# Wide attention with heads on row halves, sums per query, and values of three tiles in a row

**Profile.** The page is one execution under the profiler, slowest core; times in us unless marked ns, Lnnn a source line. Parts: engine busy times, 40 slices in busy tenths (PEclk is TensorE's granted clock), DMA queues, the critical chain, the costliest instruction groups (busy, mean ns, idle before and its releaser), DMA issues. The chain is left out here.

```text
span 1717.7 us, 22022 instructions
## 1 busy us (share of the span) xinstructions
PE 1452.5 (85%) x6801; PEld 877.0 (51%) x6801; DVE 1070.5 (62%) x1682; ACT 692.5 (40%) x912; POOL 754.6 (44%) x340
## 2 busy tenths in 40 slices
PE   3958999999999999999999999988997666688008
PEld 2834545555455455555455555545765545467008
DVE  5244565565665665665655656654687698576875
ACT  4412333333334333333333333325454433348654
POOL 2014566565665665665655656652100332102450
PEclk9968999999999999999999999997998888889558
DMA  3452223223213213213222222213101100000001
GB/s 134 192 130 57 51 58 74 53 52 88 51 40 89 50 40 89 50 44 85 57 51 71 68 52 59 57 38 122 44 1 34 52 1 1 1 0 0 0 0 50
DMA packets 77680, 93.82 MB, mean 55 GB/s; under 512 B 16064, under 2 KB 48172, under 8 KB 77638
## 3 DMA queue, kind: packets, MB, share of 16 engines
q1 hardware_dynamic: 77638, 93.28, 20.4%
HBM read 26.47 MB, written 11.12 MB: 22 GB/s over the span
## 5 line engine op out<-in xcount | busy, mean ns | idle before, releaser
L622 POOL TENSOR_TENSOR att_acc<-att_acc,att_probs 128x1024 f32<-128x1024 f32 (+1 forms) x224 | 542.3, 2421 | 228.8 <-ACT att_probs L671 157.9
L723 DVE TENSOR_REDUCE att_mx<-att_side 128x1 f32<-128x512 f32 x528 | 339.9, 680 | 138.8 <-PE att_side L833 138.8
L671 ACT ACTIVATE att_probs<-att_sc 128x1024 f32<-128x1024 f32 x256 | 259.0, 1024 | 356.2 <-PE att_sc L863 352.3
L863 PE MATMUL att_sc<-att_q,att_k 128*128 128x512 f32 (+1 forms) x1152 | 325.9, 409 | 2.9 <-DMA att_q<-att_maxrow 2.9
L871 PE MATMUL att_po<-att_probs,att_v 128*64 128x512 f32 (+1 forms) x1152 | 310.7, 618 | 0.0
L863 PEld LDWEIGHTS att_sc<-att_q,att_k 128*128 128x128 f32 (+1 forms) x1152 | 203.6, 185 | 95.0 <-issue 29.2
L833 PE MATMUL att_side<-att_k,att_q 128*128 128x512 f32 x528 | 204.1, 435 | 34.2 <-DMA att_q<-att_stage 18.0
L833 PEld LDWEIGHTS att_side<-att_k,att_q 128*128 128x128 f32 x528 | 97.2, 191 | 156.9 <-DVE att_mx L723 77.4
L617 POOL TENSOR_TENSOR att_acc<-att_probs 128x1024 f32<-128x1024 f32 x32 | 76.0, 2376 | 203.4 <-ACT att_probs L671 203.4
L753 DVE RECIPROCAL att_o_inv<-att_side 128x128 f32<-128x128 f32 x132 | 116.1, 922 | 31.5 <-PE att_side L849 31.5
L746 DVE TENSOR_TENSOR att_stage<-att_side,att_stage 128x512 fp32r<-128x512 f32 (+1 forms) x85 | 51.1, 601 | 129.5 <-ACT att_stage L647 129.5
(11 more groups left out here) (303 smaller groups left out, 2292.0 us busy)
## 6 DMA issues: line engine op xcount, KB each, us to landing
att_k<-att_stage SPq DMA_DIRECT2D x204, 128.0 KB, 2.3
att_q<-att_stage SPq DMA_DIRECT2D x68, 256.0 KB, 3.9
att_q<-att_stage SPq DMA_DIRECT2D x68, 128.0 KB, 3.7
v_scratch<-val_vs SPq DMA_DIRECT2D x16, 512.0 KB
att_v<-v_scratch SPq DMA_DIRECT2D x16, 512.0 KB
moe_raw<-w_upT SPq DMA_DIRECT2D x2, 1408.0 KB
res_x<-x SPq DMA_DIRECT2D x4, 512.0 KB, 6.0
moe_raw<-w_downT SPq DMA_DIRECT2D x2, 1024.0 KB
```

The costliest lines, as they stand in the source:

```text
L622: nc.gpsimd.tensor_tensor(a[0:rows, :, :], a[0:rows, :, :], slot[0:rows, :, :], ALU.add).then_inc(acc_done, 1)
L671: nc.scalar.activation(dst, src, ACT.Exp).then_inc(exp_done, 1)
L723: nc.vector.tensor_reduce(mx[:, i // 2, i % 2:i % 2 + 1], bank[:, :], AX.X, ALU.max).then_inc(side_done, 1)
L863: last = pe.matmul(dst[0:rows, h, :], kk[j // 2][h][:, t * P:t * P + rows], qq[j % 2][h][:, :], start=(m == 0), stop=(m == 1))
```

**Starting point.**

| what | value |
|---|---|
| median of 3 runs | 1717.3 us |
| the profiled execution | 1719.72 us, span 1717.7 us |
| PE (TensorE matmul) busy | 1452.5 us, 85% of the span |
| DVE (VectorE) busy | 1070.5 us, 62% |
| POOL (GpSimd) busy | 754.6 us, 44% |
| ACT (ScalarE) busy | 692.5 us, 40% |
| 600 to 900 us: PE, DVE, POOL, ACT busy | 294.47, 181.81, 184.91, 109.08 of 300 us |
| granted TensorE clock, 600 to 900 us | 1.00 |
| weight load of 128x128 (PEld), mean of one | 185 to 193 ns |

**Task.**

```python
xn, ln_lat = layer_norm(x, g1, b1), layer_norm(latents, g2, b2)
...
k, v = jnp.split(jnp.concatenate([xn, ln_lat], axis=1) @ Wkv, 2, axis=-1)
...
weight = jnp.einsum('bhld,bhnd->bhln', q * scale, k * scale)
weight = jnp.where(full_mask[:, None, None, :], weight, neg)
weight = jax.nn.softmax(weight.astype(jnp.float32), axis=-1)
out = jnp.einsum('bhln,bhnd->bhld', weight, v)
return out.transpose(0, 2, 1, 3).reshape(b, l, heads * dim_head) @ Wout
```

**Change tried.** The two heads of a pair stay where the projection leaves them, on the two halves of the 128 rows. Scores, maxima and outputs become matmuls over 64 rows, head after head on alternate halves; the layout DMAs go. A head's scores take four matmuls in place of two. The sums are made per query (eight one-column matmuls, one reciprocal of 8 columns), and the division moves into VectorE's addition of the output, which then goes head by head. The masked context rows are replaced by a copy of a valid row ahead of the loop, so that the maxima need no mask. The low part of the weights is made by GpSimd in the phase before. The order of a unit is new: three stretches, each with scores and maxima first and the values of three tiles at its end.

```diff
+        def _(pool):
+            pool.wait_ge(wqk_in, 16 * 4)
+            for s in range(2):
+                nc.gpsimd.tensor_copy(whigh[:, :, s, :], wraw[:, :, s, :]).then_inc(qk_high, 1)
+                pool.wait_ge(qk_high, s + 1)
+                nc.gpsimd.tensor_tensor(wrest[:, :, s, :], wraw[:, :, s, :], f32(whigh[:, :, s, :]), ALU.subtract)
...
-def side_jobs(j):
+SIDE = ("max", "cmax", "q", "k", "turn", "sum", "out")
+PAIRED = ("max", "cmax", "out")
+def unit_order(j):
     m = [("max", i) for i in range(16)]
-    k = [("k", i) for i in range(3)]
-    c0, c1, out0, out1 = ("cmax", 0), ("cmax", 1), ("out", 0), ("out", 1)
-    q, turn, total = ("q", (j + 2) % UNITS), ("turn", 0), ("sum", 0)
-    if j % 2 == 0:
-        return [(m[0:2], m[2:3]), (m[3:5], [k[0]]), (m[5:7], [total]), (m[7:8], []), (m[8:9], [k[1], m[9]]),
-                (m[10:12], [m[12], k[2]]), (m[13:16], [c0, c1]), ([turn, q], []), ([out0], [out1])]
-    return [(m[0:2], m[2:3]), (m[3:5], m[5:6]), (m[6:7], [total]), (m[7:8], []), (m[8:9], m[9:11]),
-            (m[11:13], m[13:14]), (m[14:16] + [c0], [c1]), ([turn, q], []), ([out0], [out1])]
-def attention_phase(nc, wraw, par_in, wout, mask, mask_cols, yh, yl, ctx_h, ctx_l, v_dram, x, ident):
-    steps = [side_jobs(j) for j in range(UNITS)]
-    plan = [[before + after for before, after in unit] for unit in steps]
-    flat = [job for unit in plan for step in unit for job in step]
+    s, v = [("s", t) for t in range(NKT)], [("v", t) for t in range(NKT)]
+    k = [("k", i) for i in range(3)] if j % 2 == 0 else []
+    out = [("out", i) for i in range(4)]
+    first = [s[0], *m[0:2], s[1], *m[2:4], s[2], *m[4:6], s[3], *m[6:8], *k[0:1], ("sum", 0), *v[0:3]]
+    second = [s[4], *m[8:10], s[5], *out[0:2], s[6], *m[10:12], *k[1:3], *v[3:6]]
+    third = [s[7], *m[12:14], *out[2:4], s[8], *m[14:16], ("cmax", 0), ("cmax", 1), ("q", (j + 2) % UNITS), ("turn", 0),
+             *v[6:9]]
+    return first + second + third
...
-        q12 = [[al.sb(f"q{s}{h}", [P, 2, TB], F32R) for h in range(2)] for s in range(2)]
-        q1, q2 = ([[t[:, n, :] for t in slot] for slot in q12] for n in range(2))
-        k1 = [[al.sb(f"k1{s}{h}", [P, KW], F32R) for h in range(2)] for s in range(2)]
-        k2 = [[al.sb(f"k2{s}{h}", [P, KW], F32R) for h in range(2)] for s in range(2)]
+        qh, ql, qm = ([al.sb(f"{n}{s}", [P, TB], F32R) for s in range(2)] for n in ("qh", "ql", "qm"))
+        kh, kl = ([al.sb(f"{n}{s}", [P, KW], F32R) for s in range(2)] for n in ("kh", "kl"))
...
-                    sp.dma_start(f32(q2[slot][h][DH:DH + 1, :]).rearrange("o (t p) -> o t p", p=P),
+                    sp.dma_start(f32(qm[slot][h * DH:h * DH + 1, :]).rearrange("o (t p) -> o t p", p=P),
                                  f32(maxrow[4 * h:4 * h + 4, :])).then_inc(row_in, 16)
-            def move(kind, i, highs, n, slot, kslot):
...
-                    src = f32(stage[slot][rows_of[h], 0, 0:w])
-                    if kind == "q":
-                        sp.dma_start(f32(q12[i % 2][h][HALF, :, :]),
-                                     src.unsqueeze(1).to_broadcast([DH, 2, TB])).then_inc(moved[slot], 16)
-                    else:
-                        for half in (HALF, LOWER):
-                            sp.dma_start(f32(k1[kslot][h][half, cols]), src).then_inc(moved[slot], 16)
-                sp.wait_ge(side_done, n)
-                for h in range(2):
-                    src = f32(stage[slot][rows_of[h], 1, 0:w])
-                    dst = q1[i % 2][h][LOWER, :] if kind == "q" else k2[kslot][h][HALF, cols]
-                    sp.dma_start(f32(dst), src).then_inc(moved[slot], 16)
...
-                    pool.wait_ge(norm_done, u + 1)
...
+                for dst, src in ((wh, wraw), (wl, f32(wrest[:, :, :, :]))):
+                    for s in range(2):
+                        last = nc.scalar.activation(dst[:, :, s, :], src[:, :, s, ds(p * P, P)], ACT.Copy,
+                                                    scale=0.125 if s == 0 else 1.0)
...
+                dst = qh[i % 2][:, :] if kind == "q" else kh[kslot][:, i * TB:i * TB + w]
+                nc.scalar.activation(dst, side[bank][:, 0:w], ACT.Copy).then_inc(high_done, 1)
...
+                            if j == 1 and i == 1:
+                                act.wait_ge(side_ready, p * JOBS + (PRO + last_out[0] + 1))
+                                nc.scalar.activation(wop[:, :].unsqueeze(1), wo[:, ds(p, 1), :], ACT.Copy).then_inc(wop_done, 1)
...
+            for con in (ctx_h, ctx_l):
+                nc.vector.tensor_tensor(con[:, :, :, :], f32(con[:, :, :, :]),
+                                        keep[:, :, :].unsqueeze(1).to_broadcast([P, KT, B, CP]),
+                                        ALU.mult).then_inc(kept, 1)
+            dve.wait_ge(kept, 4)
+            for con, lat in ((ctx_h, yh), (ctx_l, yl)):
+                for k in range(KT):
+                    for b in range(B):
+                        nc.vector.scalar_tensor_tensor(
+                            out=con[:, k, b, :], in0=drop[:, b, :], scalar=f32(lat[:, k, b * S:b * S + 1]),
+                            in1=f32(con[:, k, b, :]), op0=ALU.mult, op1=ALU.add).then_inc(ctx_done, 1)
...
+                elif kind == "sum":
+                    nc.vector.reciprocal(o_inv[:, :], bank[:, 0:8]).then_inc(side_done, 1)
                 elif kind == "out":
-                    tile = i
-                    dst = x[:, tile:tile + 2, :].rearrange("p t d -> p (t d)")
-                    nc.vector.tensor_tensor(dst, bank[:, :], dst, ALU.add).then_inc(side_done, 1)
+                    tile, head, local = i
+                    dve.wait_ge(side_done, n)
+                    for at in range(2):
+                        last = nc.vector.scalar_tensor_tensor(
+                            out=x[:, tile + at, :], in0=bank[:, at * D:(at + 1) * D],
+                            scalar=o_inv[:, 4 * head + local + at:4 * head + local + at + 1],
+                            in1=x[:, tile + at, :], op0=ALU.mult, op1=ALU.add)
+                    last.then_inc(side_done, 1)
...
-            def inverse(slot, quarter):
-                cols = slice(quarter * P, (quarter + 1) * P)
-                return nc.vector.reciprocal(o_inv[:, cols], side[slot][:, cols])
-            def normalise(units):
-                dve.wait_ge(sum_done, units + 1)
-                dve.wait_ge(o_copied, units + 1)
-                nc.vector.tensor_tensor(o_norm[:, :], o_raw[:, :], o_inv[:, :], ALU.mult).then_inc(norm_done, 1)
...
-                    h, tile = i // 8, (i // 2) % 4
-                    last = pe.matmul(bank[:, :], q1[unit % 2][h][:, tile * P:(tile + 1) * P],
-                                     k1[kslot][h][:, (i % 2) * TB:(i % 2 + 1) * TB], start=True, stop=True)
+                    rows, tile, half = rows_of[i % 2], i // 4, i // 2 % 2
+                    last = pe.matmul(bank[:, :], qh[unit % 2][rows, tile * P:(tile + 1) * P],
+                                     kh[kslot][rows, half * TB:(half + 1) * TB], start=True, stop=True)
                 elif kind == "cmax":
-                    pe.matmul(bank[:, 0:4 * CP], onesr[0:1, :], mrow[0:1, b, :, :].rearrange("o t c -> o (t c)"),
-                              start=True, stop=True, skip_group_check=True)
+                    rows = rows_of[i]
                     for tile in range(4):
                         last = pe.matmul(bank[:, tile * CP:(tile + 1) * CP],
-                                         q1[unit % 2][i][:, tile * P:(tile + 1) * P], k1[kslot][i][:, S:S + CP],
-                                         start=False, stop=True, skip_group_check=True)
+                                         qh[unit % 2][rows, tile * P:(tile + 1) * P], kh[kslot][rows, S:S + CP],
+                                         start=(tile == 0), stop=True, skip_group_check=True)
...
-                        last = pe.matmul(bank[rows_of[h], :], ones[:, :], acc[pslot][:, h, :], start=True, stop=True)
+                        for tile in range(4):
+                            at = 4 * h + tile
+                            last = pe.matmul(bank[:, at:at + 1], acc[pslot][:, h, tile * P:(tile + 1) * P], ones[:, :],
+                                             start=(at == 0), stop=True, skip_group_check=True)
                 elif kind == "out":
-                    pe.wait_ge(norm_done, units + (1 + 1))
+                    pe.wait_ge(o_copied, units + 1)
+                    rows = rows_of[i % 2]
                     for tile in range(2):
-                        last = pe.matmul(bank[:, tile * D:(tile + 1) * D],
-                                         o_norm[:, (2 * i + tile) * P:(2 * i + tile + 1) * P],
-                                         wo[:, ds(pslot, 1), :], start=(tile == 0), stop=True, skip_group_check=True)
+                        local = 2 * (i // 2) + tile
```

(166 more changed lines are left out.)

151 lines of the change are left out of this document (43 added, 108 removed).

**Estimate beforehand.** TensorE was taken to bound the loop: some 3.5 us a unit less work, 1 to 1.5 given back, leaves about 2.2 us times 32, 70 us. With the wait ahead of the loop, some 77 us: 1640 us, range 1580 to 1700.

**After the run.** New time over old: 1.0075, so slower.

The changed kernel takes 1729.16 us (median of five runs, 1727.78 to 1734.26), the kernel before 1717.32 us. The ratio is 1.0075, with an interval of 1.0058 to 1.0092: slower by 0.75%, where 4.5% faster was forecast. The profiled span is 1729.1 us, and 1717.7 us before.

A forecast was written before the change was run, and what follows sets the result against it.

The forecast's parts named there:

- the amount given back: In the loop, 1 to 1.5 us a unit of the saving was expected to be lost to waits around bunched maxima.
- The two 64-row halves overlap: Matmuls on different row halves run together, so scores keep 8.3 us a unit despite twice the matmuls.
- The rival that was named: Halves do not overlap on fp32r, scores take 8 us more a unit, kernel ends near 1850 us; slower overall had 0.11.
- Maxima fall from 3.7 to 1.8 us a unit: TensorE's time for the row maxima in each unit falls from 3.7 to 1.8 us if row halves overlap.
- Net TensorE work falls by 3.5 us a unit: In the loop, TensorE's savings less the dearer sums come to some 3.5 us a unit.
- the mask: The mask matmuls on TensorE, about 0.7 us a unit, go.
- the sums: TensorE's sums grow from 1 to perhaps 2.5 us a unit, since they load sixteen sets of weights.
- Values in a row: Three tiles' values in a row save six changes of form on TensorE, 1.5 to 2 us a unit.
- The row of maxima has only three values to hide behind: The turn of the maxima and its DMA have only three values as cover; part of the 1 to 1.5 us given back.
- In a burst VectorE needs 1.36 us for two maxima where TensorE needs 1.15: In bursts of scores and maxima VectorE is slower per pair than TensorE; part of the 1 to 1.5 us given back.
- The wait of 10.5 us ahead of the loop goes: Ahead of the loop, the 10.5 us wait for layout DMAs goes, partly replaced by mask work.

**Why the prediction was wrong.**

Forecast were 1640 us (1580 to 1700) for 1717.3, from 3.5 us a unit less TensorE work, 1 to 1.5 us a unit given back to waits, 32 units, and some 7 us ahead of the loop. Measured were 1729.16 us. The failed step is the amount given back: it was 3.4 us a unit (2.6 more idle time and 0.8 at half clock), more than the 2.7 us of work that was saved.

**Main cause.** TensorE's saving turned into idle time and into stretches at half clock. A unit's TensorE idle time rose from 0.64 to 3.27 us, and fifteen falls of the granted clock to half, none before, cost 0.78 us a unit. Of the 102 us that TensorE is idle from 140 to 1150 us, 70 are waits for VectorE and 32 for the row of maxima. VectorE reads a maximum in 0.68 us and must free one of three banks before the next pair can start. Cutting each of these reads to 0.42 us (half of the columns left unread), with TensorE's work left as it was, took 68 us off the changed kernel (1660.71 us) and removed every fall in the loop, where the same cut in the kernel before took off 6 us (1710.14 us). VectorE was not short of time as a whole, since its busy time fell from 592 to 499 of 980 us; what binds is when its reads come. That the three banks are part of the cause is read from the timeline and not shown: no run changed their number, or let the first matmul of a pair start when only one bank is free.

Point by point:

- *The two 64-row halves overlap.* Right: a tile's eight score matmuls take 0.9 to 1.0 us from start to start, where four took 0.93. The rival that was named, scores 8 us a unit longer and 1850 us, did not come; the slower side was reached by another way. (By its own 8 us a unit that rival comes to about 1900 us, 1640 and 32 times 8, and not to 1850.)
- *Maxima fall from 3.7 to 1.8 us a unit.* The halves overlap (two in 0.23 us), but the time of the kernel gained nothing from it. With both maxima of a pair put on one half, so that they cannot overlap (the second head's own are left out), the kernel took 1729.2 us, its unchanged time: units without a fall became about 0.5 us longer, and the falls went from fifteen to six. The Trainium skill, "TensorEngine Tiling (Array Packing)", section "PSUM Bottleneck", says that tiling speeds TensorE up but not the emptying of PSUM, which may then bound; this run agrees.
- *Net TensorE work falls by 3.5 us a unit.* Too much: the terms named (1.9 for the maxima, 0.7 for the mask, 1.5 to 2 for the values, less 1.5 for the sums) add up to 2.6 to 3.1. Busy time fell from 31.07 to 29.16 us a unit, and some 0.78 of the latter is half clock, so the work fell by about 2.7. Values in a row were oversized: a tile's 1.01 us was put 0.15 above its passes, but four matmuls at the measured pace make 0.93, a difference of 0.08. Three tiles in a row take 2.72 us (785.41 to 788.13), 0.91 a tile for 1.01, which is 0.9 us a unit where 1.5 to 2 were forecast. The sums came out cheaper, 1.88 us for a forecast 2.5.
- *The row of maxima has only three values to hide behind.* Seen, but held small: it made TensorE wait 31.6 us in the loop, about 1.05 us a unit. What was missed is that the job that makes q now stands ahead of the turn (the transpose that makes the maxima a row), so that VectorE copies the row 1.44 us after the turn's start and not 0.41. That 1.03 us is nearly all of the wait; in the interleaved order, with the turn ahead of q, it was 0.41 us again and the wait was gone, though no run moved q alone. With the wait put behind three of the first tile's four terms it went to 1.1 us and the kernel to 1718.73 us, only 10 us less, since the falls rose from fifteen to twenty-four.
- *In a burst VectorE needs 1.36 us for two maxima where TensorE needs 1.15.* Also seen, and taken for a difference of 0.2 us a pair, with one sum for all waits. Missed, too, is that paired jobs that stand right behind a pair of maxima (outputs, context maxima) wait for its reads as well, 0.78 and 1.08 us each unit, and that VectorE has no maxima to read while three tiles of values run.
- *The clock.* Not in the sum at all. The Trainium skill, "TensorE: Matmul & The Clock Gate", section "A second HAM failure mode: psum-queue depth-cycling", tells of a kernel whose cycling through PSUM banks left TensorE idle so often between groups that its clock swung between its two levels. The trace agrees in part: of the fifteen falls five came right behind a wait for a bank and ten behind the sums; with VectorE's reads shortened the loop had none of either.
- *The wait of 10.5 us ahead of the loop goes.* Right: the first scores start at 129.80 us, not 140.45, a gain of 10.65 us where the sum had about 7.

With both waits cut (half the columns read, the row waited for later) the kernel took 1641.91 us at a clock of 1.00 in the loop. That this is close to the forecast does not bear it out, since the kernel leaves half of VectorE's reading of the maxima out. An interleaved order of the same jobs (the values of one tile at a time between the maxima), with nothing left out, reached only 1712.94 us: it ended the wait for the row, but kept the paired jobs' waits for VectorE, and its values took 1.01 us a tile again. Whether some order with all the work kept reaches the forecast is open.

**What to carry to other kernels.**

Overlapping two matmuls that feed the same reader saves TensorE's time and not the reader's: look how long the reader takes for what they write, how many banks stand between them, and whether a second pair stands right behind the first. Before grouping work by kind, list what every other engine does in each group; here VectorE, 60% busy with its work spread out, bound the loop when that work was packed, although it was less of it. When a change makes TensorE less busy, put a price on the clock too, from rows at both levels.

**What the runs showed of the hardware.**

- Busy time does not tell whether the clock holds. Ahead of one fall TensorE shows 2.83 busy of 3.00 us, but its work there was sixteen one-column matmuls, 0.12 us each, and a wait. With 64 columns in each the same sixteen took 1.89 us, no more than the 1.94 with one, and the falls behind them ended. They ended too with the sums at one column and VectorE's reads cut to 0.42 us, so such sums alone do not bring a fall. The Trainium skill, "TensorEngine Tiling (Array Packing)", section "Instruction Overhead", says that a matmul of one column takes as long as one of 60; this agrees, though here the sixteen weight loads beside them, 1.86 us back to back, would hide either.
- The falls move. They went from behind the sums to behind the context maxima when the sums were widened (fifteen to seventeen), and became more (twenty-four) when a wait of one us was taken out elsewhere. They ended only when the waits for VectorE got shorter.
- The same values took 2.79 us at full clock and 4.49 us across a fall: 1.7 us for one, in a loop whose units without a fall repeat within 0.2 us (those that make k and those that do not, each among their like).
